# Head pairs side by side in the array's columns, and softmax weight sums from pairs of exps

**Profile.** How to read it: one execution, slowest core, us unless ns; L and a number is a source line. 1 busy time by engine, 2 the same in 40 slices (tenths; PEclk the granted TensorE clock), 3 DMA queues, 4 the chain that set the end, 5 groups by cost and what they waited for, 6 DMA issues and landing times.

```text
span 870.2 us, 11935 instructions; the slowest of 8 cores (862.6 to 870.2 us)
## 1 busy us (share of the span) xinstructions
PE 827.1 (95%) x3960; PEld 345.9 (40%) x3960; DVE 339.2 (39%) x432; ACT 329.4 (38%) x388; POOL 54.5 (6%) x104
## 2 busy tenths in 40 slices
PE   7688999998999999999999999999999999999998
PEld 2233333332333333344444444444444444444443
DVE  1554446765665875654112112222221121122222
ACT  1356778887888888433111110000111111110000
POOL 8000000000000000011100000000200000000000
PEclk9999999999999999999999999999999999999999
DMA  8999923000000011009631322000571221001223
GB/s 117 163 165 203 236 73 97 2 1 1 1 1 1 1 23 27 2 5 141 98 49 24 49 32 42 1 1 0 74 120 26 48 42 32 1 0 49 98 102 140
DMA packets 25751, 49.77 MB, mean 57 GB/s; under 512 B 1760, under 2 KB 5856, under 8 KB 25696
## 3 DMA queue, kind: packets, MB, share of 16 engines
q0 software_dynamic: 17264, 32.25, 24.6%
q1 hardware_dynamic: 8432, 16.78, 5.7%
HBM read 72.88 MB, written 8.39 MB: 93 GB/s over the span
## 4 chain that ended last, share of the span: by engine, by line
PE 83%; ACT 7%; issue 5%; DVE 2%; DMA 2%; ACTq 0%; POOL 0%; DVEq 0%; POOLq 0%
PE pm L507 19%; PE ps L464 13%; PE ps L469 13%; PE ps L316 6%; PE pu L469 6%; PE pu L464 6%; ACT att L536 6%; PE pu L330 6%; PE pu L332 5%; PE pm L303 3%; PE pm L339 2%; DMA xh<-x 2%; PE pm L224 2%; DVE xh L597 1%; PE pm L273 1%
## 5 line engine op out<-in xcount | busy, mean ns | idle before, releaser
L536 ACT ACTIVATE att<-ps 128x1024 bf16<-128x1024 f32 x256 | 247.5, 1022 | 68.6 <-PE ps L316 67.6
L507 PE MATMUL pm<-hid,att 128*128 128x512 bf16 x768 | 166.1, 379 | 2.4 <-DVE hid L751 2.4
L562 ACT ACTIVATE kva<-ps 128x512 bf16<-128x512 f32 x64 | 38.1, 596 | 248.9 <-PE ps L464 248.9
L507 PEld LDWEIGHTS pm<-hid,att 128*128 128x128 bf16 x768 | 75.0, 98 | 93.5 <-issue 3.4
L316 PE MATMUL ps<-att,kva 64*128 64x512 bf16 x512 | 88.7, 386 | 20.8 <-ACT att L536 16.5
L751 DVE SCALAR_TENSOR_TENSOR hid<-ps,kva 128x512 bf16<-128x512 f32 x64 | 44.0, 691 | 160.0 <-PE ps L469 160.0
L330 PE MATMUL pu<-att,kvt 128*128 128x512 bf16 x256 | 99.4, 388 | 1.7 <-ACT att L536 1.6
L332 PE MATMUL pu<-att,kvt 128*128 128x512 bf16 x256 | 98.5, 385 | 0.0
L777 DVE TENSOR_TENSOR xr<-pm,xr 128x512 f32<-128x512 f32 x64 | 44.3, 692 | 124.2 <-PE pm L507 124.2
L316 PEld LDWEIGHTS ps<-att,kva 64*128 64x128 bf16 x512 | 27.0, 93 | 93.3 <-issue 87.3
L464 PE MATMUL ps<-xh,wgu 128*128 128x512 bf16 x256 | 60.5, 379 | 0.0
(11 more groups left out here) (98 smaller groups left out, 643.5 us busy)
## 6 DMA issues: line engine op xcount, KB each, us to landing
xr<-x SPq DMA_DIRECT2D x4, 2048.0 KB, 17.7
out<-xr SPq DMA_DIRECT2D x7, 1024.0 KB, 4.5
att<-wd POOLq DMA_DIRECT2D x24, 256.0 KB, 12.1
xh<-x POOLq DMA_DIRECT2D x4, 1024.0 KB, 28.2
xr<-wq POOLq DMA_DIRECT2D x8, 512.0 KB, 42.9
hid<-wo POOLq DMA_DIRECT2D x8, 512.0 KB, 68.2
wgu<-wg POOLq DMA_DIRECT2D x12, 256.0 KB, 4.1
wgu<-wu POOLq DMA_DIRECT2D x12, 256.0 KB, 4.9
```

What stands on the lines that cost most here:

```text
L507: m = e.matmul((M0, M1)[i % 2], WD[:, c * 1024 + o * 128:c * 1024 + (o + 1) * 128], hid_at(c, tb), start=(c == 0), stop=(c == NHALF - 1))
L536: e.activation(PT[s % NP], PS[s % 2], AF.Exp, scale=SC_ATTN).then_inc(a_exp, 1)
L562: e.activation(SILU[n % 4], GU[n % 3][0], AF.Silu, scale=INV127).then_inc(a_silu, 1)
```

**Old kernel.**

- median of 3 runs: 871.8 us (871.2 to 873.36)
- profiled execution: 872.5 us, span 870.2 us on the slowest core
- TensorE busy: 827.1 us (95%)
- VectorE busy: 339.2 us (39%)
- ScalarE busy: 329.4 us (38%)
- GpSimd busy: 54.5 us (6%)
- exps, 128x1024: x256, 247.5 us
- value matmuls, 128x512: x512, 99.4 + 98.5 us
- score matmuls, 64x512: x512, 88.7 us
- reciprocal, 128x512: x16, 53.6 us, 3353 ns each

**Task.**

```python
# per core: x is [2048, 1024]; 8 heads of 256, latent rank 64, hidden 3072
x = x + attn(layernorm(x))     # q = x Wq^T; latent = x Wkv^T; k = latent Wk^T; v = latent Wv^T
#   attn = softmax(q k^T / 16) v, heads joined, then @ Wo^T
x = x + ffn(layernorm(x))      # (silu(x Wg^T) * (x Wu^T)) Wd^T, integer weights times 1/127
```

**Patch.** Both heads of a pair now write one bank: the value matmuls have 64 columns of weights each, head 0 to partitions 0 to 63 and head 1 to partitions 64 to 127. The columns of ones are gone from them. VectorE adds the exps of two steps (128x1024, bf16), and a pair of matmuls with 64 columns of ones sums that over the keys, once per two steps and three groups later. The reciprocal is cut in halves, and the copies that shifted halves between partitions are gone. The cast and the square of the second layer norm's input go to GpSimd for three of the four blocks. VectorE's program is interleaved with the pair sums group by group.

```diff
-NP = 9
+NP = 8
+NR = 3
@@ gpsimd
+            for n in range((NTB - 1) * NCH):
+                tb, o = n // NCH, n % NCH
+                e.wait_ge(v_wo, n + 1)
+                e.wait_ge(p_qp, NPAIR * (tb + 1))
+                e.tensor_copy(xh_at(o, tb), xr_at(o, tb)).then_inc(g_xb, 1)
+                e.wait_ge(g_xb, n + 1)
+                if tb > 0:
+                    e.wait_ge(p_sq, NTB + tb)
+                e.tensor_mul(SQ2[:, o * 512:(o + 1) * 512], xh_at(o, tb), xh_at(o, tb)).then_inc(g_sq, 1)
@@ tensor, values(s)
-                P = PT[s % NP]
-                e.matmul(UA, kvt[:, kc * 192:kc * 192 + 128], P[:, 0:512],
-                         start=(kc == 0), stop=(kc == NKC - 1))
-                e.matmul(UB, kvt[:, kc * 192 + 64:kc * 192 + 192], P[:, 512:1024],
-                         start=(kc == 0), stop=(kc == NKC - 1)).then_inc(p_pv, 1)
+                for hd in (0, 1):
+                    m = e.matmul(UV[hd * 64:hd * 64 + 64, :], kvt[:, kc * 64:(kc + 1) * 64],
+                                 PT[s % NP][:, hd * 512:(hd + 1) * 512],
+                                 start=(kc == 0), stop=(kc == NKC - 1))
+                m.then_inc(p_pv, 1)
+
+            def weights(n):
+
+                e.wait_ge(v_pr, n + 1)
+                if n >= 8 and n % 8 == 0:
+                    e.wait_ge(v_den, n // 8)
+                for hd in (0, 1):
+                    m = e.matmul(UD[hd * 64:hd * 64 + 64, :], ones, PR[n % NR][:, hd * 512:(hd + 1) * 512],
+                                 start=(n % 8 == 0), stop=(n % 8 == 7))
+                m.then_inc(p_den, 1)
@@ tensor, end of attend(u, g)
+                if u * 8 + g >= 3:
+                    weights(u * 8 + g - 3)
@@ scalar, expo(s)
                 if s >= NP:
                     e.wait_ge(p_pv, s - NP + 1)
+                    e.wait_ge(v_pr, (s - NP) // 2 + 1)
@@ vector
+            def pair_sum(n):
+
+                e.wait_ge(a_exp, 2 * n + 2)
+                if n >= NR:
+                    e.wait_ge(p_den, n - NR + 1)
+                e.tensor_add(PR[n % NR], PT[2 * n % NP], PT[(2 * n + 1) % NP]).then_inc(v_pr, 1)
@@ vector, sums(u) and attended(u): two copies, two half copies, one reciprocal, two half products become
+                e.tensor_copy(UEV, UV).then_inc(v_uev, 1)
...
+                e.tensor_copy(DEN, UD).then_inc(v_den, 1)
...
+                at = slice(half * 256, half * 256 + 256)
+                e.reciprocal(RDEN[:, at], DEN[:, at]).then_inc(v_rden, 1)
...
+                e.tensor_mul(UT[u // NPAIR % 2][u % NPAIR], UEV, RDEN).then_inc(v_u, 1)
@@ vector, the loop over units
+            for u in range(1, NU):
                 tb, p = u // NPAIR - 1, u % NPAIR
+                for g in range(8):
+                    pair_sum(u * 8 + g - 1)
+                    if g == 0:
+                        sums(u - 1)
+                    if g == 2:
+                        weight_sums(u - 1)
+                        one_over(u - 1, 0)
+                    if g == 3:
+                        one_over(u - 1, 1)
+                    if g == 4:
+                        attended(u - 1)
...
```

More of the change, by code:

```diff
@@ L69, in build_program @@
     hid_f = hid.bitcast(F32)
-    UEV = [hid_f[:, 10240 + i * 512:10240 + (i + 1) * 512] for i in range(2)]
+    UEV = hid_f[:, 10240:10752]
+    DEN = hid_f[:, 10752:11264]
     RDEN = hid_f[:, 11264:11776]
@@ L77, in build_program @@
     RB = [rb[:, 0:512], rb[:, 512:1024], hid[:, 23552:24064], hid[:, 24064:24576]]
+    pr = nc.alloc_sbuf_tensor("pr", [128, (NR - 1) * 1024], BF16).ap()
     att = nc.alloc_sbuf_tensor("att", [128, 12288], BF16).ap()
@@ L81, in build_program @@
     PT = [att[:, 1024 + i * 1024:1024 + (i + 1) * 1024] for i in range(NP)]
+    PR = [att[:, 9216:10240]] + [pr[:, i * 1024:(i + 1) * 1024] for i in range(NR - 1)]
     UT = [[att[:, 10240 + p * 512:10240 + (p + 1) * 512] for p in range(NPAIR)],
@@ L87, in build_program @@
     SILU = [kva[:, i * 512:(i + 1) * 512] for i in range(4)]
-    kvt = nc.alloc_sbuf_tensor("kvt", [128, NKC * 192], BF16).ap()
+    kvt = nc.alloc_sbuf_tensor("kvt", [128, NKC * 64], BF16).ap()
+    ones = nc.alloc_sbuf_tensor("ones", [128, 64], BF16).ap()
     wat = nc.alloc_sbuf_tensor("wat", [128, NPAIR * 1024], BF16).ap()
@@ L101, in build_program @@
     PM = nc.alloc_psum_tensor("pm", [128, 1024], F32).ap()
-    UA, UB = PU[:, 0:512], PU[:, 512:1024]
+    UV, UD = PU[:, 0:512], PU[:, 512:1024]
     M0, M1 = PM[:, 0:512], PM[:, 512:1024]
@@ L114, in build_program @@
     d_wd, d_out = sem("d_wd"), sem("d_out")
+    g_xb, g_sq = sem("g_xb"), sem("g_sq")
     g_init, g_zero = sem("g_init"), sem("g_zero")
@@ L118, in build_program @@
     p_kv, p_kvt, p_wat, p_msb = sem("p_kv"), sem("p_kvt"), sem("p_wat"), sem("p_msb")
-    p_qp, p_s, p_pv, p_wo = sem("p_qp"), sem("p_s"), sem("p_pv"), sem("p_wo")
+    p_qp, p_s, p_pv, p_den, p_wo = sem("p_qp"), sem("p_s"), sem("p_pv"), sem("p_den"), sem("p_wo")
     p_gate, p_up, p_down = sem("p_gate"), sem("p_up"), sem("p_down")
@@ L128, in build_program @@
     v_uev, v_den, v_rden, v_u = sem("v_uev"), sem("v_den"), sem("v_rden"), sem("v_u")
+    v_pr = sem("v_pr")
     v_wo, v_xb, v_h, v_down = sem("v_wo"), sem("v_xb"), sem("v_h"), sem("v_down")
@@ L154, in _ @@
                                     pattern=[[-1, 64]], channel_multiplier=1).then_inc(g_init, 1)
-                    e.memset(kvt.rearrange("p (k c) -> p k c", c=192)[:, :, 64:128], 1.0).then_inc(g_init, 1)
+                    e.memset(ones, 1.0).then_inc(g_init, 1)
                     e.dma_start(out=WKV, in_=wkv_d).then_inc(d_wkv, 16)
@@ L286, in kv @@
                 for c in range(NCH):
-                    m = e.matmul(UA if tb == 0 else M0, WKV[:, c * 128:(c + 1) * 128], xh_at(c, tb),
+                    m = e.matmul(UV if tb == 0 else M0, WKV[:, c * 128:(c + 1) * 128], xh_at(c, tb),
                                  start=(c == 0), stop=(c == NCH - 1))
@@ L294, in kv_turn @@
                     kc = tb * 4 + i
-                    m = e.matmul((UB if tb == 0 else M0)[:, i * 64:(i + 1) * 64], kva[0:64, kc * 128:(kc + 1) * 128], ident,
+                    m = e.matmul((UD if tb == 0 else M0)[:, i * 64:(i + 1) * 64], kva[0:64, kc * 128:(kc + 1) * 128], ident,
                                  start=True, stop=True)
@@ L327, in values @@
                 elif kc == 0:
-                    e.wait_ge(v_uev, 2 * u)
-                P = PT[s % NP]
-                e.matmul(UA, kvt[:, kc * 192:kc * 192 + 128], P[:, 0:512],
-                         start=(kc == 0), stop=(kc == NKC - 1))
-                e.matmul(UB, kvt[:, kc * 192 + 64:kc * 192 + 192], P[:, 512:1024],
-                         start=(kc == 0), stop=(kc == NKC - 1)).then_inc(p_pv, 1)
+                    e.wait_ge(v_uev, u)
+                for hd in (0, 1):
[11 more added lines that the diff above has]
+                m.then_inc(p_den, 1)
             def project(tb, o, M, lo=0, hi=NPAIR):
-                e.wait_ge(v_u, 2 * NPAIR * (tb + 1))
+                e.wait_ge(v_u, NPAIR * (tb + 1))
                 for p in range(lo, hi):
@@ L444, in _ @@
                         e.wait_ge(v_wo, w + NCH)
-                        e.wait_ge(v_xb, w + NCH)
+                        e.wait_ge(g_xb, w + NCH)
                         mean(NTB + tb, M1, 4 * g - 12, 4 * g - 8)
@@ L448, in _ @@
                         e.wait_ge(v_mean, tb + 1)
-                        e.wait_ge(v_sq, NTB + w + NCH)
+                        e.wait_ge(g_sq, w + NCH)
                         mean_sq(NTB + tb, M1, SQ2, 4 * g - 20, 4 * g - 16)
@@ L461, in gate_up @@
                     if n == 2:
-                        e.wait_ge(v_uev, 2 * NU)
+                        e.wait_ge(v_uev, NU)
+                        e.wait_ge(v_den, NU)
                 for k in range(NCH):
@@ L475, in _ @@
             values(NSTEP - 1)
-            for n in range(4):
+            gate_up(0)
+            for i in range(3, 0, -1):
+                weights(NSTEP // 2 - i)
+            for n in range(1, 4):
                 gate_up(n)
@@ L486, in _ @@
             e.wait_ge(v_wo, NTB * NCH)
-            e.wait_ge(v_xb, NTB * NCH)
+            e.wait_ge(v_xb, NCH)
             mean(2 * NTB - 1, M0)
@@ L612, in first_chain, with second_mean @@
                                        op0=ALU.add, op1=ALU.subtract).then_inc(v_var, 1)
-            def second_chain(tb, M):
+            def second_mean(tb, M):
                 n = NTB + tb
                 e.wait_ge(p_mean, n + 1)
-                e.wait_ge(v_u, 2 * min((tb + 1) * NPAIR + 3, NU))
+                e.wait_ge(v_u, min((tb + 1) * NPAIR + 3, NU))
                 e.tensor_copy(MEAN, M).then_inc(v_mean, 1)
@@ L622, in second_chain, with second_var, second_centre @@
                 e.tensor_mul(var_t, MEAN, MEAN).then_inc(v_msq, 1)
+                e.wait_ge(v_cent, n)
+                e.tensor_copy(mb, MEAN).then_inc(v_mb, 1)
+            def second_var(tb, M):
+                n = NTB + tb
```

(92 more changed lines are left out.)

**Forecast.** It took TensorE to bound the attention stage, ScalarE close behind, feed-forward unchanged. About -0.11 us per group over 128 groups gave -14 us, of which 11 us were taken off: 861 us, range 846 to 882.

**Outcome.** Run time went up by 1.8%.

| | before | after |
|---|---|---|
| median | 871.5 us (870.27 to 873.36) | 887.47 us (885.92 to 888.88) |
| ratio | | 1.0185 (95% interval 1.0168 to 1.0203) |
| span of the profiled execution | 870.2 us | 886.1 us |

The change made the kernel slower by about 16 us. First the page of the kernel after: busy time by engine, then the shares of the chain that ended last.

The account below looks back on a forecast made before the run.

Parts of the forecast that it names:

- Column tiles overlap: Attention stage: the two 64-column value tiles run side by side as row tiles do, four value matmuls falling from 0.87 to 0.43 us.
- TensorE's sum of about -0.11 us per group, 11 us in all: Attention groups of two steps: cheaper values less weight sums and a tile-shape change; 128 groups give -14 us, 11 us taken.
- took 3 us off for ScalarE: Attention groups: ScalarE needs 2.04 us against a period near 2.24 us, so most passes through: 11 us taken of 14.
- the 0.22 us of the forecast: Attention stage, TensorE: the weight sums add one pair of column-tile matmuls per two steps, costing 0.22 us.
- the 0.10 us forecast: Attention stage, TensorE: a third change of tile shape adds 0.10 us to each group of two steps.
- A saving and two costs: TensorE, per group: values from 0.87 to 0.43 us, against 0.22 us for weight sums and 0.10 us for tile shape.
- VectorE off the path because it is near 80% busy: Attention stage: eight pair sums per unit, 5.5 us, less some 3.2 us removed, leave VectorE near 80% busy, off the path.
- the price of a pair sum: VectorE, attention stage: one pair sum takes about 0.69 us, judged from 425 ns for 512 and 2282 ns for 4096 elements.
- Unless GpSimd slows it: Reservation on VectorE in the attention stage: it stays off the path unless GpSimd, given casts and squares, slows it; no size.
- The strongest way to the other side: Attention stage: column tiles do not overlap, 0.5 us more per group, about 930 us; slower by over 0.3% had chance 0.21.

**Why the prediction was wrong: the matmuls got cheaper as counted, but their results came late.**

The main cause: with sums made from pairs of exps, each unit's softmax sums arrive three groups late and behind pair sums in VectorE's order, and in-order TensorE, with the scores for ScalarE behind the matmul that waits, stands still for them. Letting the two readers of late VectorE results read later or from another bank, with the same work on every engine, took back 14 of the 16 us by which the change was slower (887.5 to 874.2 us; 8.6 and 5.4 us by the ratios). The 11 us of gain that TensorE's smaller work would have given went mostly into VectorE's additions and the place of the sum matmuls. Both together show in a kernel with TensorE's same number of value and sum matmuls, in the same tiles, but with sums taken right behind the values from the exps of every second step, and no additions on VectorE: it took 858.8 us. It leaves half of the exps out of the softmax sums, so it measures the price of the sums and is no way to have them.

**Column tiles overlap: right.** It was said that four value matmuls go from 0.87 to 0.43 us. They take 0.46 us until the next kind begins. The Trainium skill, "TensorEngine Tiling (Array Packing)", section "Key Properties", says that tiles operate independently and can run matmuls in parallel; by that rule, the trace agrees (0.46 us for four that took 0.87 us).

**TensorE's sum of about -0.11 us per group, 11 us in all: right in size, partly by luck.** The kernel of 858.8 us is 11 us (ratio 0.9871) below the kernel before. But the single terms did not come true. The sum counted each of the 128 groups as bound by TensorE, and took 3 us off for ScalarE. With the sums of all but the last step of a unit left out as well, the same count gives 42 us less, and the kernel took 848.2 us, 23 to 24 us less. From there to one pair of sum matmuls per two steps are 112 pairs, 25 us at the 0.22 us of the forecast; 11 us were measured by the medians and 13 by the ratios. And with value and sum matmuls in column tiles at every step, which has the slots of before and one more change of tile shape per group, the kernel took 875.9 us, 4.2 us more and not 13: TensorE's long groups grew by 0.07 to 0.12 us, near the 0.10 us forecast, but groups as long as their two exps (1.82 us) did not grow at all. A saving and two costs, each too large, cancelled. The same page and section of the Trainium skill say that a change of tiling mode drains TensorE; the trace has about 0.1 us between scores and the next kind.

**VectorE off the path because it is near 80% busy: this step failed.** The forecast share was about right (75% in the best stretch; its own terms, 34.43 us plus 2.3 us more for each of 3.1 units in 56 us, give 74%) and so was the price of a pair sum (0.69 us forecast, 0.68 us alone and 0.74 us beside GpSimd). But the share was never what mattered. What mattered was when one product was ready. In the first unit of each of the last three blocks the output projection waited 2.8 to 3.2 us for the attended product and ScalarE 4.0 to 4.4 us, and the granted clock was 0.54 to 0.65 in the 4 us around or behind the wait. Moving only that projection two groups later, with no work changed, brought 887.5 to 879.6 us. Then in the last unit the sums of squares waited 1.4 us, three times, for VectorE's late copy of the mean; a bank of their own brought 879.6 to 874.2 us.

**The rest is shared by the additions and the place of the sum matmuls.** From 874.2 us, dropping the additions gave 866.8 us; keeping them and putting the sum matmuls behind the values gave 867.4 us. By ratios these are 6.4 and 5.6 us of the 13.3 us down to the kernel of 858.8 us. The two were not taken out together from this kernel, so that they add up is argued, and the last 1 to 2 us (eight exp buffers instead of nine, the projection's new place, VectorE's order) are open.

**How much of it is the lower clock** no run separates. From 60 to 375 us the granted clock stood at its lower level for 18 us in the changed kernel, as a mean of the eight cores, 7 us in the kernel before and 8 us with the projection later. In the changed kernel the core with most of it (31 us) took 3.7 us longer than those with 17 us; by that, an estimate, the 11 us more cost about 3 of the 16 us.

**"Unless GpSimd slows it": it does, at no cost that was measured.** Pair sums took 736 ns beside GpSimd's casts and squares and 679 ns without, but with casts and squares back on VectorE, 12 us more work there, the kernel took 888.0 us, the same. VectorE's load as such is not the limit either: with the additions kept and the sum matmuls early, VectorE was busier than in the changed kernel (131 against 118 us of 168) and the kernel 20 us faster.

**The strongest way to the other side was the wrong one.** It was column tiles that don't overlap, for 930 us (0.5 us in each of 128 groups gives 936). The real one was visible before: the diff puts the sum matmuls three groups behind and the product in group 4, the very group in which the unchanged TensorE program reads it, and the page before had the length of a reciprocal (3.35 us, more than a group of about 2.24 us).

**What to carry to other kernels.**

When work moves from the busiest engine to one with room, do not stop at the room: follow each result from the instruction that now makes it, through everything that stands before it in its engine's order, to the first instruction that reads it, and compare with when that reader is reached. A reader in an in-order engine that feeds others costs more than its own wait: here TensorE waited 2.9 us, ScalarE 4.1 us, the clock was lower after it, and the unit grew by 4.0 us (22.7 against 18.7). If a result must come later, move its readers later, or give them another buffer, in the same change; and look whose input that makes late in turn (the next unit grew by 1.4 us).

**What the runs showed of the hardware that was not expected.**

- Two 64-column matmuls with all 128 rows and different moving data overlap as two 64-row ones do: four take about 0.46 us, at 405 ns mean from start to modelled end.
- One more change of tile shape per group cost 4.2 us in 128 groups: 0.07 to 0.12 us in groups where TensorE is the limit, nothing in groups as long as their two exps.
- A GpSimd product of 128x512 bf16 took 1163 ns on average (GpSimd's spans are rough) where VectorE took 425 ns in the kernel before, and VectorE's pair sums were 8% longer beside GpSimd's work (736 against 679 ns).
- At TensorE's three waits of 2.8 to 3.2 us its granted clock fell: 0.54 and 0.61 in the two stretches of 4 us at the second wait, 0.60 and 0.65 in 4 us at the others.
